# Routing work of six tiles moved ahead of the last tile, and ten instead of eight experts added through one-hot products

### What does this kernel compute?

```python
logits = xf @ w_cls.T                                  # 1024 tokens, 64 routes
scores = softmax(logits)
_, topk_idx = top_k(scores + bias, 8)
w = take_along_axis(scores, topk_idx); w = w / (w.sum(-1) + 1e-20) * 1.5
routed = topk_idx < 32                                 # 32 experts, 32 empty routes
buf = zeros((32, 128, 256)).at[expert, position].set(x_of_token, mode='drop')
g, u = split(einsum('ech,ehf->ecf', buf, w_gate_up), 2)
y = einsum('eci,eih->ech', silu(g) * u, w_down)        # per expert and slot
out = x + sum over the experts of a token of w * y, * (1 + weight of the empty routes)
```

### What does the change do?

Three things are changed. The masks, digits and one-hots of the first two groups of eight experts are made for tiles 0 to 5 in the units between the routing of those tiles and the last tile's logits; behind the logits only tiles 6 and 7 are left. The experts 2, 6, 10, 14, 18, 22, 26, 29, 30, 31 are added through one-hot products, where it was 5, 11, 17, 23, 28, 29, 30, 31. An extra gather of the first 128 tokens, issued into buffer 7 before the lists exist, is left out, and the first gather of a group waits for the list itself, not for its float copy too.

```diff
-COMBINE = (5, 11, 17, 23, 28, 29, 30, 31)
+COMBINE = (2, 6, 10, 14, 18, 22, 26, 29, 30, 31)
...
             def gather(e):
 
                 if e % EG == 0:
-                    pool.wait_ge(S["list_ready"], 2 * (e // EG + 1))
+                    pool.wait_ge(S["list_ready"], 2 * (e // EG) + 1)
                 if e >= 8:
                     pool.wait_ge(S["ye_ready"], ye_count(e - 8))
-                elif e == 7:
-                    pool.wait_ge(xe_loaded[7], 16)
...
-            g.indirect_dma_start(out=XE[:, 7, 0:D], out_offset=None, in_=x_in.rearrange("b j d -> (b j) d"),
-                                 in_offset=bass.IndirectOffsetOnAxis(ap=first_token[:, :], axis=0),
-                                 bounds_check=DUMP - 1, oob_is_err=True).then_inc(xe_loaded[7], 16)
...
             def list_grid(n):
 
-                pe.wait_ge(S["onehot_ready"], 2 * n + 2)
+                pe.wait_ge(S["onehot_ready"], 2 * n + 6)
...
+            late = [(i, c) for i, e in enumerate(COMBINE) for c in range(4) if e + 4 + c >= NE]
+            LATE = [[(i, c) for i, c in late if COMBINE[i] < NE - 4], [(i, c) for i, c in late if COMBINE[i] == NE - 3],
+                    [(i, c) for i, c in late if COMBINE[i] > NE - 3]]
...
                 if s in (NE, NE + 1):
-                    assert COMBINE[s - NE + 4] == s - 4
-                    for c in range(4):
-                        combine(s - NE + 4, c)
+                    for i, c in LATE[s - NE]:
+                        combine(i, c)
...
-            for i in (6, 7):
-                for c in range(4):
-                    combine(i, c)
+            for i, c in LATE[2]:
+                combine(i, c)
...
-            def onehots(n, part=None):
+            def onehots(n, part=None, lo=0, hi=NT):
...
                 if at_unit(n, 1) is not None and q == NT:
                     route_chosen(0, EARLY)
+                    route_masked(0, EARLY)
+                    route_digits(0, EARLY, 1)
...
                 if at_unit(n, WP_H + 1) is not None and q == NT:
-                    route_masked(0, EARLY)
+                    onehots(0, None, 0, EARLY)
                 if at_unit(n, WP_H + 2) is not None and q == NT:
                     side_norm("r", q - 1)
-                    route_digits(0, EARLY, 1)
+                    onehots(1, None, 0, EARLY)
...
-            onehots(0)
+            onehots(0, None, EARLY)
             list_diagonal(0)
             tokens(0)
-            onehots(1)
+            onehots(1, None, EARLY)
```

More of the change, by code:

```diff
@@ L242, in decoder_kernel @@
         slot_token = sb("slot_token", [P, NE], U32)
-        first_token = sb("first_token", [P, 1], U32)
         names = """x_loaded x2_loaded w0_loaded bkv_loaded front_step ctx_loaded wp_loaded w_loaded w1_loaded w2_loaded low_loaded rows_ready
@@ L516, in _ @@
                    allow_small_or_imprecise_dtypes=True).then_inc(S["const_ready"], 1)
-            g.iota(first_token[:, :], pattern=[[0, 1]], base=0, channel_multiplier=1).then_inc(S["const_ready"], 1)
             g.memset(roundc[:, 0:1], ROUND).then_inc(S["const_ready"], 1)
@@ L951, in _ @@
             keep_warm(7, 16)
-            pe.wait_ge(S["const_ready"], 18)
+            pe.wait_ge(S["const_ready"], 17)
             for s in range(NT + 1):
@@ L1316, in _ @@
                 if s < NE:
-                    pe.wait_ge(xe_loaded[s % 8], 16 * (s // 8 + (2 if s % 8 == 7 else 1)))
+                    pe.wait_ge(xe_loaded[s % 8], 16 * (s // 8 + 1))
                     if s >= 1:
@@ L1394, in _ @@
                 norm_stats(0, s, 0)
-            dve.wait_ge(S["const_ready"], 18)
+            dve.wait_ge(S["const_ready"], 17)
             v.tensor_reduce(third[:, :], identf[:, 64:P].rearrange("p (a b) -> p b a", a=2)[:, 0:1, :], AX.X, ALU.add).then_inc(S["front_step"], 1)
@@ L1714, in route_digits @@
                 step(v.tensor_tensor(val6[:, lo:hi, :], per_tile(tok6[:, :], lo, hi, NE), p6, ALU.subtract))
-            def onehots(n, part=None):
+            def onehots(n, part=None, lo=0, hi=NT):
                 experts = slice(EG * n, EG * n + EG)
-                spread = lambda a, c: a[:, :, experts].unsqueeze(3).to_broadcast([P, NT, EG, c])
-                digits = lambda c: iota6[:, 0:c].unsqueeze(1).unsqueeze(1).to_broadcast([P, NT, EG, c])
+                spread = lambda a, c: a[:, lo:hi, experts].unsqueeze(3).to_broadcast([P, hi - lo, EG, c])
+                digits = lambda c: iota6[:, 0:c].unsqueeze(1).unsqueeze(1).to_broadcast([P, hi - lo, EG, c])
                 if part in (None, 0):
-                    v.tensor_tensor(LO6[:, n, :, :, :], digits(8), spread(lo6, 8), ALU.is_equal).then_inc(S["list_step"], 1)
+                    v.tensor_tensor(LO6[:, n, lo:hi, :, :], digits(8), spread(lo6, 8), ALU.is_equal).then_inc(S["list_step"], 1)
                 if part in (None, 1):
-                    v.tensor_tensor(HI6[:, n, :, :, :], digits(16), spread(hi6, 16), ALU.is_equal).then_inc(S["onehot_ready"], 1)
+                    v.tensor_tensor(HI6[:, n, lo:hi, :, :], digits(16), spread(hi6, 16), ALU.is_equal).then_inc(S["onehot_ready"], 1)
                 if part in (None, 2):
-                    dve.wait_ge(S["list_step"], 3 * n + 1)
-                    v.tensor_tensor(VL6[:, n, :, :, :], LO6[:, n, :, :, :], spread(val6, 8), ALU.mult).then_inc(S["onehot_ready"], 1)
+                    dve.wait_ge(S["list_step"], n + 1 if hi == EARLY else 3 * n + 3)
+                    v.tensor_tensor(VL6[:, n, lo:hi, :, :], LO6[:, n, lo:hi, :, :], spread(val6, 8), ALU.mult).then_inc(S["onehot_ready"], 1)
             def list_diagonal(n):
@@ L1739, in tokens @@
                 v.tensor_tensor(pick6[:, n % 2, :, :], found, low6[:, :].unsqueeze(1).to_broadcast([P, EG, 8]), ALU.mult).then_inc(S["list_step"], 1)
-                dve.wait_ge(S["list_step"], 3 * n + 2)
+                dve.wait_ge(S["list_step"], 3 * n + 4)
                 v.tensor_reduce(list6[:, n % 2, :], pick6[:, n % 2, :, :], AX.X, ALU.add).then_inc(S["list_step"], 1)
-                dve.wait_ge(S["list_step"], 3 * n + 3)
+                dve.wait_ge(S["list_step"], 3 * n + 5)
                 v.tensor_scalar(slot_token[:, EG * n:EG * n + EG], list6[:, n % 2, :], slot6[:, 0:1], None, ALU.add).then_inc(S["list_ready"], 1)
```

### What does the profiler show before the change?

How to read it: one execution, slowest core, us unless ns; L and a number is a source line. 1 busy time by engine, 2 the same in 40 slices (tenths; PEclk the granted TensorE clock), 3 DMA queues, 4 the chain that set the end, 5 groups by cost and what they waited for, 6 DMA issues and landing times.

```text
span 564.5 us, 10773 instructions
## 1 busy us (share of the span) xinstructions
PE 434.6 (77%) x3760; PEld 279.5 (50%) x3794; DVE 432.5 (77%) x894; ACT 326.3 (58%) x610; POOL 253.9 (45%) x367
## 2 busy tenths in 40 slices
PE   7977846677988887678777777776678879777885
PEld 3535623445555655254444444453345347665764
DVE  6899897889599768989989899989896853312246
ACT  2654333544785755688788897978893115333440
POOL 6766010015297646023536345353311158878860
PEclk9999976999999999898999999999998999999899
DMA  8870000000007003499999999999998969885556
GB/s 284 219 255 0 2 1 0 1 0 2 1 13 138 1 2 39 93 164 166 186 188 186 180 182 182 183 180 184 183 187 185 302 185 274 213 212 88 90 79 213
DMA packets 186165, 74.03 MB, mean 131 GB/s; under 512 B 159136, under 2 KB 183648, under 8 KB 186112
## 3 DMA queue, kind: packets, MB, share of 16 engines
q1 hardware_dynamic: 179984, 64.30, 55.5%
q0 software_dynamic: 5040, 8.00, 7.4%
q10 hardware_dynamic: 1088, 1.05, 0.6%
HBM read 27.69 MB, written 7.88 MB: 63 GB/s over the span
## 4 chain that ended last, share of the span: by engine, by line
DVE 29%; PE 27%; issue 14%; POOL 10%; ACT 10%; DMA 9%; SPq 0%; POOLq 0%; DVEq 0%; ACTq 0%
DMA A<-A 6%; ACT A L885 5%; DVE AT L1567 5%; DVE nm L1752 5%; PE ps L947 3%; POOL sums L691 3%; DMA A<-x_rows,slot_token 2%; POOL A L681 2%; PE ps L1138 2%; PE ps L1126 2%; PE ps L1331 2%; PE ps L1040 2%; DVE XN L1375 2%; PE ps L1150 1%; ACT A L777 1%
## 5 line engine op out<-in xcount | busy, mean ns | idle before, releaser
L885 ACT ACTIVATE A<-ps,b,sq 128x1024 int16<-128x1024 f32 x128 | 153.5, 1203 | 37.0 <-DVE b L1759 25.9
L1752 DVE TENSOR_REDUCE nm<-ps 128x1 f32<-128x1024 f32 x128 | 152.7, 1211 | 5.3 <-PE ps L1213 4.9
L1213 PE MATMUL ps<-big,ctx_sb 128*128 128x512 bf16 x226 | 71.8, 389 | 27.6 <-ACT A L885 23.5
L1223 PEld LDWEIGHTS ps<-VI,A 128*128 128x128 f16 x1024 | 39.5, 96 | 69.4 <-DMA A<-A 55.4
L1223 PE MATMUL ps<-VI,A 128*128 128x16 f16 x1024 | 45.2, 170 | 25.3 <-DMA A<-A 24.9
L625 POOL TENSOR_SCALAR b<-nm,sq 128x1 f32<-128x1 f32 x61 | 16.1, 265 | 107.6 <-DVE nm L1752 94.7
L1824 DVE TENSOR_TENSOR AT<-AT,ps 128x128 f32<-128x128 f32 x32 | 9.2, 287 | 59.2 <-ACT AT L901 59.2
L681 POOL DMA_INDIRECT A<-x_rows,slot_token x32 | 35.5, 1108 | 23.7 <-DVE big L1744 14.2
L691 POOL DMA_INDIRECT sums<-XN,slot_token x24 | 38.5, 1606 | 8.6 <-issue 6.4
L1213 PEld LDWEIGHTS ps<-big,ctx_sb 128*128 128x128 bf16 x256 | 19.9, 98 | 42.9 <-ACT A L885 32.6
L930 PE MATMUL ps<-identb 128*128 128x512 bf16 x140 | 36.6, 404 | 2.6 <-POOL identb L502 2.6
(11 more groups left out here) (310 smaller groups left out, 1041.0 us busy)
## 6 DMA issues: line engine op xcount, KB each, us to landing
A<-in SPq DMA_DIRECT2D x32, 256.0 KB, 3.5
A<-in SPq DMA_DIRECT2D x32, 128.0 KB, 4.3
A<-in SPq DMA_DIRECT2D x2, 1024.0 KB, 13.7
sums<-zeros SPq DMA_DIRECT2D x4, 512.0 KB, 5.1
A<-A SPq DMA_TRANSPOSE x128, 3.4
X<-in SPq DMA_DIRECT2D x2, 512.0 KB, 4.0
big<-in SPq DMA_DIRECT2D x1, 1024.0 KB, 9.2
ctx_sb<-in SPq DMA_DIRECT2D x1, 1024.0 KB, 15.6
```

The source lines that it names most:

```text
L885: a.activation(Y5[:, n % YB, :], ps[:, 2 * ((n + 1) % 3):2 * ((n + 1) % 3) + 2, :], ACT.Exp, scale=sq5[:, q, h:h + 1], bias=b5[:, n % 4:n ...
L1213: done = T.matmul(ps[:, 2 * ((n + 1) % 3) + c, :], QT5[:, q % 2, h // 2, h % 2, :], KT5[:, h // 2, c * 512:(c + 1) * 512], start=True, sto ...
L1223: done = T.matmul(ps[:, 6 + q % 2, h * HD:(h + 1) * HD], PT5h[:, m % YB, k, :], VI[:, k, h * HD:(h + 1) * HD], start=(k == 0), stop=(k == 7))
L1752: v.tensor_reduce(nm5[:, n % 4:n % 4 + 1], ps[:, 2 * ((n + 1) % 3):2 * ((n + 1) % 3) + 2, :].rearrange("p a c -> p (a c)"), AX.X, ALU.max, ...
```

### What were the times without the change?

| | us |
|---|---|
| time, median of 3 (lowest, highest) | 566.49 (565.12, 567.3) |
| the profiled execution, time | 566.54 |
| the profiled execution, span | 564.5 |
| PE busy | 434.6 (77%) |
| DVE busy | 432.5 (77%) |
| ACT busy | 326.3 (58%) |
| POOL busy | 253.9 (45%) |

### What was expected?

VectorE's chain from the last logits to the first list, then GpSimd pacing the expert loop, were taken as the bounds; 1.6 + 3.8 - 1.0 + 1.4 = 5.8 us gave 560.7 us, range 557.8 to 564.0 us.

### Faster or slower?

The kernel needs nearly the same time, 0.44% less.

| | before | after |
|---|---|---|
| time, median of 20 (lowest, highest), us | 566.66 (563.96, 569.79) | 564.43 (560.13, 571.3) |
| ratio to before, 95% interval | | 0.9956 [0.9936, 0.9975] |
| the profiled execution: time, span, us | 566.54, 564.5 | 565.29, 563.6 |

The change is faster by 0.44% (0.25 to 0.64%), some 2.5 us; the forecast was 5.8 us. The ratio leaves out the two slow runs of the kernel after (568.63 and 571.3 us), which is why it gives more than the 2.2 us between the medians. 560.7 us was predicted, 564.4 us measured, just above the range's upper end of 564.0 us.

A forecast was written before the change was run, and what follows sets the result against it.

The forecast's parts named there:

- Two scatters fewer make the last gather 3.8 us earlier: Expert loop, paced by GpSimd: 18 scatters instead of 20 up to the last gather, each holding GpSimd 1.89 us; 3.8 us earlier.
- The 1 us that was taken off for TensorE's ten more quarters of one-hot products: Expert loop: ten quarters of 0.82 us, 8 us, mostly fit TensorE's gather waits; GpSimd leads only narrowly, so 1 us off.
- A shorter sum behind the last expert ends the kernel 1.4 us earlier: Tail, behind the last expert's gate product: half of expert 26 instead of expert 28's whole 2.78 us sum; 1.4 us less.
- Routing takes 1.6 us from the first gather: VectorE's chain from last logits to first list: one-hots for two tiles take 0.8 us instead of 2.43; 1.6 us won.
- The sum: Whole kernel: routing 1.6, loop 3.8 less 1.0, tail 1.4 give 5.8 us, from 566.5 to 560.7 us.
- The rival, a loop paced by TensorE and VectorE: Expert loop: 26 steps at 0.35 us above GpSimd's mean cost 9 us, giving 570 us; chance of slower 0.04.

### Why was the prediction right in its direction and wrong in its size?

The main cause of the measured gain: GpSimd paces the expert loop, and two scatters fewer stand ahead of its last gather. In the profiles the stretch from the first to the last gather fell from 82.59 to 78.78 us; over all eight profiled kernels it is 81.55 to 83.45 us with eight experts added through one-hot products and 78.78 to 79.43 us with ten. With the ten experts alone it is 79.02 us, and that kernel took 565.2 us beside 567.77 us of before (ratio 0.9947, 0.9904 to 0.9991), as much as the whole change. The main cause why only 2.5 us of 5.8 were seen: the end of the kernel changed hands. TensorE ended 4.34 us earlier, but VectorE then waited 3.35 us for the loads of the first of the two arrays to which the scatters add; these loads start when the second-last scatter has landed. Without the last two scatters that wait was gone in the changed kernel, and the stretch from the last gather to the end fell from 27.40 to 23.82 us; in the kernel before, the same removal changed it only from 26.01 to 25.97 us.

- **Two scatters fewer make the last gather 3.8 us earlier: right.** In the profiles it is 3.81 us. The 1 us that was taken off for TensorE's ten more quarters of one-hot products was not needed: between the first and the last gather these products went from 12.6 to 19.9 us, and TensorE's waits for gathered rows fell from 13.7 to 5.8 us. GpSimd's time from a scatter's start to the next gather's stayed the same (1.89 us before, 1.90 after).
- **A shorter sum behind the last expert ends the kernel 1.4 us earlier: this is the step that failed.** The work did shrink, from 2.78 to 1.47 us, and from the last transposes to its own end TensorE needs 14.17 us instead of 16.00. But the step followed TensorE alone. The second path from the last gather, the last four scatters, the loads of the sums and the adds, was not priced. It takes 27.40 us in the kernel after, so that the stretch grew by 1.39 us where 1.4 us were to be saved: 2.8 us of the miss. It had almost no slack before: there the last load of the first array was issued at 549.7 us and landed 4.5 us later, just as the adds began at 554.18 us; and with the routing part alone, whose TensorE tail is the old one, VectorE already waits 0.25 us for the loads. So nothing could be saved, and then the loads took longer as well: from the last gather to the first of them it is 9.70 us before and 9.64 after, but from there to the adds 5.99 us before and 7.34 after. The loads of the second array now start 2.56 us behind the first of these loads, at 548.40 us (before, 4.26 us behind it, at 552.45 us); whether that is the reason was not tried. The four scatters go to two arrays in turn, and each waits until the one before it in its array has landed. That agrees with the Trainium skill, page "DMA: Bandwidth & Descriptors", section "Rules for kernel authors": an accumulating DMA reads its destination and writes it later, so the earlier one's semaphore must be waited for. The trace puts a number to that wait here: 3.78 us from the second-last scatter's start to its landing.
- **Routing takes 1.6 us from the first gather: right on the chain; what it is worth at the end stays open.** From the last logits to the first gather it is 1.43 us less. The early work fitted where it was put, or nearly: the stretch that holds it, from the last reciprocal of the attention to the last logits, took 10.28 to 10.99 us in the five profiles with it and 8.93 to 10.34 us in the three without. The routing part alone took 568.52 us beside 567.77 us (ratio 1.0, 0.9958 to 1.0042): no gain is seen, but the interval would hide one of 1.6 us. In its trace the first transposes stand 5.86 us behind the first gather's start instead of at most 3.85, and GpSimd waits 2.70 us at the first scatter. The earlier gather meets the weight loads of four experts: the DMA engines are 0.95 busy in its first 5 us, and with those loads held back 0.31, with the transposes at 2.89 us. The Trainium skill says on the same page, in "Issuing engines are not separate DMA queues", that DMAs of all issuing engines run on the same 16 engines and interleave; the two shares agree. That explains the late rows, and not the time: with the loads held back the time was still that of before (0.9996, 0.9959 to 1.0032), and in the changed kernel, whose rows were used 4.94 us behind the gather's start, the loop took no longer for it (78.78 us, and 79.09 us with the loads held back and the rows used at 3.28 us).
- **The sum.** With the tail as 1.4 us lost instead of won, and without the 1 us of caution, the forecast would be 5.8 - 2.8 + 1.0 = 4.0 us. From the last two tiles' logits to the end the traces agree with that: 121.24 us before, 117.39 us after, 3.85 us less. The step from there to the 2.5 us measured (1.4 to 3.6 by the interval) is not explained. With the routing at nothing the sum would be 2.4 us, but no run shows that it is worth nothing in the changed kernel, so that this closeness may be luck. In the two profiled executions 2.95 of the 3.85 us are lost ahead of those logits, 2.55 of them before any of the moved work.
- **The rival, a loop paced by TensorE and VectorE, did not come.** From the first gather to the last the loop got 3.8 us shorter, not longer.

Left open: the stretch ahead of the first six tiles' logits, which the change doesn't touch, ended at 426.1 to 427.3 us in the three profiles without the routing part and at 426.5 to 431.7 us in the five with it. The granted TensorE clock goes along with it in part: over the first 426 us its mean was 0.94 of its upper level, 2.4 GHz, in the three profiles that ended at 430.2 us or later, and 0.95 or 0.96 in the five that ended at 428.4 us or earlier. Over all executions the mean was 0.952 with the routing part alone and 0.951 in the kernel before beside it, so nothing shows that the early work lowers the clock. The 1.63 us by which the changed kernel is later there than the kernel before, at 0.96 both, stay unexplained, and one profile a kernel can't say whether they are chance.

### What carries over to other kernels?

Before a tail is made shorter, follow every path from the last common point to the end, here the last gather, and write down the slack of the second longest: a gain is cashed in only up to that slack. A step that paces a loop can be worth its whole price for each time it is left out, as the two scatters were here (3.81 us for two steps of 1.9 us). An earlier transfer wins nothing by itself: here its rows came late while the DMA engines were busy with other loads, and where they came early the loop got no shorter.

### What did the runs show of the hardware?

- Rows of an indirect gather were used 5.86 us behind its start while the DMA engines were 0.95 busy with weight loads, and 2.89 us behind it when they were 0.31 busy.
- From the start of the second-last adding scatter to the issue of the load that waits for it, it took 3.65 to 3.99 us in all eight kernels; the scatter's own instruction took about 1.6 us of that.
- TensorE stood still for 2 us or more at an early expert's gate product in some kernels of either kind (2.08 us after, 2.03 us with the ten experts alone, 2.00 us in the kernel before without its last two scatters, 3.60 us in the changed kernel with loads held back), with no releaser that the profile shows. What it is was not tried.
